# Moving the r*h remainder, the kept part of the state and x1 plus bias from GpSimd to VectorE and ScalarE

## What was changed

The remainder of r*h (`rh_lo`) and the product with the old state (`keep`) go to VectorE, the factor 1-z (`kg`) to ScalarE as an activation with scale -0.5 and bias 0.5, x1 plus bias (`x1_bo`) to VectorE. GpSimd keeps the copy of x and the two inverse square roots. The lists of all engines are new; the set of matmuls is the same. Since `x1_bo` is now made with lag 1, the norm of x1 also waits for the sums with the bias of the pair before.

```diff
@@ -39,49 +39,48 @@
 
 
 TENSOR_ORDER = in_order("""
-    turn2:11+2 v:21+1 score:14+2 turn:12+2 turn2:12+2 score:15+2 wl:20+1 w:21+1 turn:13+2 wl:21+1
-    turn2:13+2 score:16+2 u:00 score:17+2 turn:14+2 ul:00 turn2:14+2 t:20+1 t:21+1 turn:15+2 turn2:15+2
-    u:01 turn:16+2 turn2:16+2 mix:13+2 ul:01 turn:17+2 turn2:17+2 a:00 mix:17+2 x1:00+1 spread:10+2 a:01
-    k:00+1 r:00 rl:00 r:01 q:00+1 rl:01 v:00 z:00 z:01 w:00 wl:00 v:01 w:01 wl:01 o:10+2 vv:00+1 ol:10+2
-    t:00 t:01 u:10 u:11 ul:10 score:00+1 score:01+1 a:10 score:02+1 turn:00+1 turn2:00+1 score:03+1 a:11
-    ul:11 score:04+1 turn:01+1 turn2:01+1 r:10 score:05+1 rl:10 turn:02+1 turn2:02+1 r:11 score:06+1
-    rl:11 turn:03+1 z:10 v:10 turn2:03+1 z:11 score:07+1 turn:04+1 turn2:04+1 w:10 x1:10+1 turn:05+1
-    wl:10 turn2:05+1 v:11 w:11 wl:11 q:10+1 turn:06+1 turn2:06+1 vv:10+1 turn:07+1 turn2:07+1 mix:03+1
-    t:10 t:11 k:10+1 mix:07+1 u:20 u:21 a:20 a:21 ul:20 spread:00+1 ul:21 r:20 rl:20 r:21 rl:21 o:00+1
-    v:20 z:20 score:10+1 score:11+1 w:20 ol:00+1 score:12+1 turn:10+1 turn2:10+1 score:13+1 z:21
-    turn:11+1
+    turn:13+2 turn2:13+2 score:17+2 t:20+1 turn:14+2 turn2:14+2 t:21+1 u:00 turn:15+2 turn2:15+2 u:01
+    turn:16+2 turn2:16+2 mix:13+2 turn:17+2 turn2:17+2 a:00 spread:10+2 mix:17+2 x1:00+1 a:01 ul:00
+    k:00+1 ul:01 q:00+1 r:00 rl:00 r:01 rl:01 z:00 z:01 v:00 w:00 wl:00 v:01 w:01 wl:01 vv:00+1 o:10+2
+    ol:10+2 t:00 t:01 u:10 u:11 ul:10 ul:11 score:00+1 score:01+1 a:10 score:02+1 turn:00+1 turn2:00+1
+    a:11 score:03+1 score:04+1 turn:01+1 turn2:01+1 r:10 r:11 rl:10 turn:02+1 rl:11 turn2:02+1 v:10
+    score:05+1 turn:03+1 turn2:03+1 z:10 score:06+1 turn:04+1 turn2:04+1 score:07+1 z:11 x1:10+1 w:10
+    wl:10 turn:05+1 v:11 w:11 turn2:05+1 wl:11 q:10+1 turn:06+1 turn2:06+1 vv:10+1 t:10 turn:07+1
+    turn2:07+1 mix:03+1 t:11 k:10+1 u:20 u:21 a:20 a:21 ul:20 mix:07+1 ul:21 r:20 spread:00+1 rl:20 r:21
+    rl:21 z:20 v:20 o:00+1 ol:00+1 score:10+1 score:11+1 v:21 score:12+1 turn:10+1 turn2:10+1 score:13+1
+    z:21 w:20 turn:11+1 turn2:11+1 score:14+1 wl:20 w:21 turn:12+1 wl:21 turn2:12+1 score:15+1
+    score:16+1
 """)
 SCALAR_ORDER = in_order("""
-    pT:16+2 pT:17+2 a_hi:00 x1T_hi:00+1 sc:10+2 a_hi:01 k_hi:00+1 r_tanh:00 rh_hi:00 oT_hi:10+2
-    q_hi:00+1 r_tanh:01 rh_hi:01 z_tanh:00 z_tanh:01 cand:00 cand:01 hT_hi:00 hT_hi:01 h_hi:00 h_hi:01
-    exp:00+1 exp2:00+1 exp:01+1 a_hi:10 exp2:01+1 pT:00+1 exp:02+1 a_hi:11 exp2:02+1 pT:01+1 exp:03+1
-    exp2:03+1 pT:02+1 r_tanh:10 r_tanh:11 exp:04+1 exp2:04+1 rh_hi:10 z_tanh:10 pT:03+1 exp:05+1
-    rh_hi:11 exp2:05+1 pT:04+1 x1T_hi:10+1 exp:06+1 exp2:06+1 exp:07+1 exp2:07+1 pT:05+1 z_tanh:11
-    cand:10 cand:11 q_hi:10+1 pT:06+1 pT:07+1 hT_hi:10 hT_hi:11 h_hi:10 h_hi:11 k_hi:10+1 a_hi:20
-    a_hi:21 sc:00+1 x_hi:00 oT_hi:00+1 xT_hi:00 x_hi:01 xT_hi:01 r_tanh:20 r_tanh:21 rh_hi:20 rh_hi:21
-    exp:10+1 exp2:10+1 exp:11+1 exp2:11+1 pT:10+1 exp:12+1 z_tanh:20 exp2:12+1 pT:11+1 exp:13+1
-    z_tanh:21 exp2:13+1 pT:12+1 cand:20 exp:14+1 exp2:14+1 cand:21 pT:13+1 exp:15+1 exp2:15+1 pT:14+1
-    exp:16+1 exp2:16+1 pT:15+1 exp:17+1 exp2:17+1
+    exp:15+2 exp2:15+2 pT:14+2 exp:16+2 exp2:16+2 pT:15+2 exp:17+2 exp2:17+2 pT:16+2 pT:17+2 a_hi:00
+    sc:10+2 x1T_hi:00+1 a_hi:01 k_hi:00+1 r_tanh:00 r_tanh:01 q_hi:00+1 z_tanh:00 rh_hi:00 rh_hi:01
+    kg:00 z_tanh:01 oT_hi:10+2 cand:00 kg:01 cand:01 hT_hi:00 hT_hi:01 h_hi:00 h_hi:01 exp:00+1
+    exp2:00+1 exp:01+1 exp2:01+1 a_hi:10 pT:00+1 a_hi:11 exp:02+1 exp2:02+1 pT:01+1 exp:03+1 r_tanh:10
+    exp2:03+1 pT:02+1 exp:04+1 exp2:04+1 pT:03+1 r_tanh:11 rh_hi:10 exp:05+1 rh_hi:11 z_tanh:10
+    exp2:05+1 pT:04+1 x1T_hi:10+1 exp:06+1 z_tanh:11 kg:10 cand:10 exp2:06+1 kg:11 exp:07+1 pT:05+1
+    cand:11 q_hi:10+1 pT:06+1 exp2:07+1 hT_hi:10 pT:07+1 hT_hi:11 h_hi:10 h_hi:11 k_hi:10+1 a_hi:20
+    a_hi:21 x_hi:00 x_hi:01 xT_hi:00 sc:00+1 r_tanh:20 xT_hi:01 r_tanh:21 oT_hi:00+1 rh_hi:20 z_tanh:20
+    rh_hi:21 kg:20 exp:10+1 exp2:10+1 exp:11+1 exp2:11+1 pT:10+1 exp:12+1 exp2:12+1 z_tanh:21 kg:21
+    pT:11+1 cand:20 exp:13+1 exp2:13+1 cand:21 pT:12+1 exp:14+1 exp2:14+1 pT:13+1
 """)
 VECTOR_ORDER = in_order("""
-    mask:17+2 mask2:17+2 y1:20+1 inverse:10+2 norm1:20+1 x1T_lo:00+1 a_lo:00 a_lo:01 norm2:00+2 rh:00
-    oT:10+2 q_lo:00+1 rh:01 oT_lo:10+2 k_lo:00+1 m:00 h_new:00 m:01 h_new:01 hT_lo:00 vb:00+1 hT_lo:01
-    h_lo:00 h_lo:01 mask:00+1 mask2:00+1 mask:01+1 mask2:01+1 mask:02+1 mask2:02+1 mask:03+1 a_lo:10
-    mask2:03+1 a_lo:11 mask:04+1 mask2:04+1 mask:05+1 rh:10 rh:11 mask2:05+1 mask:06+1 mask2:06+1
-    mask:07+1 mask2:07+1 x1T_lo:10+1 y2:10+2 m:10 h_new:10 m:11 norm2:10+2 h_new:11 h_lo:10 h_lo:11
-    q_lo:10+1 vb:10+1 hT_lo:10 k_lo:10+1 hT_lo:11 inverse:00+1 a_lo:20 a_lo:21 oT:00+1 oT_lo:00+1
-    x_lo:00 rh:20 x_lo:01 rh:21 xT_lo:00 xT_lo:01 mask:10+1 mask2:10+1 mask:11+1 mask2:11+1 mask:12+1
-    mask2:12+1 mask:13+1 mask2:13+1 y2:00+1 mask:14+1 mask2:14+1 mask:15+1 mask2:15+1 m:20 h_new:20
-    mask:16+1 m:21 mask2:16+1 h_new:21
+    inverse:10+2 norm1:20+1 a_lo:00 oT:10+2 x1T_lo:00+1 a_lo:01 k_lo:00+1 rh:00 rh:01 rh_lo:00 rh_lo:01
+    norm2:00+2 oT_lo:10+2 keep:00 m:00 keep:01 q_lo:00+1 h_new:00 m:01 h_new:01 vb:00+1 hT_lo:00
+    hT_lo:01 h_lo:00 h_lo:01 mask:00+1 mask2:00+1 mask:01+1 mask2:01+1 mask:02+1 mask2:02+1 a_lo:10
+    mask:03+1 mask2:03+1 a_lo:11 y2:10+2 mask:04+1 mask2:04+1 rh:10 mask:05+1 mask2:05+1 rh:11 mask:06+1
+    mask2:06+1 rh_lo:10 rh_lo:11 mask:07+1 mask2:07+1 x1T_lo:10+1 keep:10 norm2:10+2 m:10 keep:11
+    h_new:10 m:11 h_new:11 hT_lo:10 q_lo:10+1 h_lo:10 h_lo:11 k_lo:10+1 x1_bo:00+1 inverse:00+1 hT_lo:11
+    x1_bo:10+1 a_lo:20 vb:10+1 a_lo:21 x_lo:00 xT_lo:00 oT:00+1 x_lo:01 rh:20 xT_lo:01 rh:21 oT_lo:00+1
+    rh_lo:20 rh_lo:21 mask:10+1 mask2:10+1 mask:11+1 mask2:11+1 mask:12+1 keep:20 mask2:12+1 mask:13+1
+    y2:00+1 keep:21 mask2:13+1 mask:14+1 m:20 mask2:14+1 mask:15+1 h_new:20 mask2:15+1 m:21 mask:16+1
+    h_new:21 mask2:16+1 mask:17+1 mask2:17+1 y1:20
 """)
 POOL_ORDER = in_order("""
-    x1_bo:00+2 rh_lo:20+1 rh_lo:21+1 x1_bo:10+2 kg:20+1 npow2:00+2 keep:20+1 kg:21+1 keep:21+1 npow:20+1
-    rh_lo:00 rh_lo:01 kg:00 keep_x:00 keep:00 kg:01 keep:01 rh_lo:10 rh_lo:11 kg:10 keep:10 kg:11
-    keep:11 npow2:10+2
+    npow2:00+2 npow:20+1 npow2:10+2 keep_x:00
 """)
 DMA_ORDER = in_order("""
-    k_sh:00+1 q_sh:00+1 k_st:00+1 q_st:00+1 xload:00 q_sh:10+1 k_sh:10+1 q_st:10+1 k_st:10+1 store:00+2
-    store:10+2
+    k_sh:00+1 q_sh:00+1 k_st:00+1 q_st:00+1 xload:00 store:00+2 store:10+2 q_sh:10+1 k_sh:10+1 q_st:10+1
+    k_st:10+1
 """)
 
 
@@ -127,6 +126,7 @@
         mask = sb("mask", [P, C, N])
         ident = sb("ident", [P, P])
         power = sb("power", [P, C * PAIR])
+        half = sb("half", [P, 1])
         raw_bias = sb("raw_bias", [P, 7, C])
         bias_r, bias_z, bias_v = sb("bias_r", [P, C]), sb("bias_z", [P, C]), sb("bias_v", [P, C])
         bias_q = sb("bias_q", [P, C])
@@ -624,6 +624,12 @@
                     wait_ge(act, h_new, nth(i, G, C * (s - 1) + c))
                     nc.scalar.activation(z_tanh[:, c, :], gate_bank[c][:], ACT.Tanh,
                                          bias=bias_z[:, c:c + 1], scale=0.5).then_inc(z_tanh_made, 1)
+                if name == "kg":
+
+                    act.wait_ge(z_tanh_made, one)
+                    wait_ge(act, h_new, nth(i, G, C * (s - 1) + c))
+                    nc.scalar.activation(kept[:, c, :], z_tanh[:, c, :], ACT.Identity, bias=half[:],
+                                         scale=-0.5).then_inc(keep_made, 1)
                 if name == "cand":
                     act.wait_ge(v_prod, one)
                     nc.scalar.activation(gate_bank[2 + c][:], gate_bank[2 + c][:], ACT.Tanh,
@@ -678,7 +684,7 @@
                     act.wait_ge(oT_made, batch)
                     copy(flat(oT_hi), flat(oT), oT_hi_made)
 
-            GATED = ("a_hi", "r_tanh", "rh_hi", "z_tanh", "cand", "hT_hi", "h_hi", "xT_hi", "x_hi")
+            GATED = ("a_hi", "r_tanh", "rh_hi", "z_tanh", "kg", "cand", "hT_hi", "h_hi", "xT_hi", "x_hi")
 
             def body(pairs):
                 for name, a, b, lag in plan:
@@ -726,6 +732,7 @@
                                             ALU.subtract).then_inc(lo_ready, 1)
 
             nc.vector.memset(power[:], -0.5)
+            nc.vector.memset(half[:], 0.5)
             for c in range(C):
                 split_xT(0, c)
             for n in range(C):
@@ -763,6 +770,14 @@
                     nc.vector.scalar_tensor_tensor(out=rhT[:, c, :], in0=r_tanh[:, c, :], scalar=1.0,
                                                    in1=h_old(), op0=ALU.add,
                                                    op1=ALU.mult).then_inc(rh_made, 1)
+                if name == "rh_lo":
+                    dve.wait_ge(rh_hi_made, one)
+                    rest(rhT_lo[:, c, :], rhT[:, c, :], rhT_hi[:, c, :], rh_lo_made)
+                if name == "keep":
+                    dve.wait_ge(keep_made, one)
```

(38 more changed lines are left out.)

## The computation

```python
h = x
for _ in range(3):
    av = concat([adj @ h, adj @ h])
    z = sigmoid(lin(av, w3_w, w3_b) + lin(h, u3_w, u3_b))
    r = sigmoid(lin(av, w4_w, w4_b) + lin(h, u3_w, u3_b))
    hv = tanh(lin(av, w5_w, w5_b) + lin(r * h, u5_w, u5_b))
    h = (1.0 - z) * h + z * hv
x1 = layernorm(x + h)
q, k, v = (x1 @ W + b, split into 8 heads of 32)
attn = softmax(q k^T / sqrt(32) + (1 - adj) * -1e9)
out = layernorm(x1 + (attn v) @ Wo + bo)
```

## Baseline

| what | value |
|---|---|
| time, median of 3 | 1453.29 us (1452.51 to 1456.38) |
| profiled execution | 1451.78 us, its span 1450.0 us |
| busy: TensorE, VectorE, ScalarE, GpSimd | 1367.3, 961.0, 903.9, 429.9 us |
| TensorE idle, 0 to 120 us | 29.6 us |
| TensorE idle, 120 to 1350 us | 30.3 us |
| TensorE idle, 1350 to 1450 us | 22.8 us, granted clock 0.56 to 0.74 from 1380 us on |
| GpSimd: factor 1-z; its product with the state; x1 plus bias | 96 of 623 ns; 64 of 1288 and 32 of 1452 ns; 32 of 1524 ns |
| ScalarE: a rounded part of 128x512 | 591 ns |
| VectorE: normalization for the output, 128x256; for x1, 128x256 | 64 of 651 ns; 64 of 409 ns |

### Profiler output for the unedited kernel

The page is one execution under the profiler, slowest core; times in us unless marked ns, Lnnn a source line. Parts: engine busy times, 40 slices in busy tenths (PEclk is TensorE's granted clock), DMA queues, the critical chain, the costliest instruction groups (busy, mean ns, idle before and its releaser), DMA issues.

```text
span 1450.0 us, 28284 instructions
## 1 busy us (share of the span) xinstructions
PE 1367.3 (94%) x8832; PEld 1146.8 (79%) x8832; DVE 961.0 (66%) x2477; ACT 903.9 (62%) x2191; POOL 429.9 (30%) x390
## 2 busy tenths in 40 slices
PE   5889999999999999999999999999999999999887
PEld 4668787887878788787878878787887878788665
DVE  3455857667685766768576676867667686766743
ACT  3447666576666657666665766666666665666643
POOL 1233223223322332332233234223323322332200
PEclk9999999999999999999999999999999999999975
DMA  4102122211212221121222212222121222212100
GB/s 130 37 21 64 34 73 59 71 45 37 63 47 72 58 64 48 34 63 51 72 58 55 54 35 63 54 72 58 44 61 36 63 57 72 58 42 59 37 8 15
DMA packets 66850, 77.82 MB, mean 54 GB/s; under 512 B 14336, under 2 KB 43776, under 8 KB 66816
## 3 DMA queue, kind: packets, MB, share of 16 engines
q1 hardware_dynamic: 66816, 77.39, 19.9%
HBM read 21.77 MB, written 8.39 MB: 21 GB/s over the span
## 4 chain that ended last, share of the span: by engine, by line
PE 68%; DVE 11%; issue 10%; ACT 9%; DMA 1%; DVEq 0%; SPq 0%; ACTq 0%; POOL 0%; POOLq 0%
PE gate_bank L363 42%; PE turn_bank L516 6%; PE score_bank L363 3%; PE mix_bank L532 3%; PE turn_bank L363 3%; PE score_bank L498 3%; ACT stage L664 3%; PE gate_bank L433 2%; DVE move L770 2%; DVE hT_lo L696 2%; PE mix_bank L363 2%; DVE hT L777 2%; ACT hT_hi L579 1%; PE score_bank L451 1%; DVE stage L855 1%
## 5 line engine op out<-in xcount | busy, mean ns | idle before, releaser
L934 POOL TENSOR_TENSOR rhT_lo<-rhT,rhT_hi 128x512 fp32r<-128x512 f32 x96 | 135.6, 1418 | 737.8 <-ACT rhT_hi L579 737.7
L664 ACT ACTIVATE stage<-stage,neg_max 128x256 f32<-128x256 f32 x512 | 254.6, 500 | 88.2 <-DVE neg_max L855 88.2
L855 DVE CUSTOM_DVE_ANT_0 stage<-score_bank,mask 128x256 f32<-128x256 f32 x512 | 196.8, 419 | 116.0 <-ACT stage L664 77.0
L363 PE MATMUL gate_bank<-aT_hi,w_hi 128*128 128x512 f32 x576 | 236.5, 411 | 8.0 <-ACT aT_hi L579 5.9
L363 PE MATMUL gate_bank<-aT_hi,w_lo 128*128 128x512 f32 x576 | 228.3, 396 | 0.0
L579 ACT ACTIVATE probsT<-turn_bank 128x512 f32<-128x512 f32 x256 | 151.6, 592 | 77.9 <-PE turn_bank L516 77.8
L363 PE MATMUL gate_bank<-aT_lo,w_hi 128*128 128x512 f32 x576 | 181.6, 396 | 0.0
L516 PE MATMUL turn_bank<-ident,stage 128*128 128x128 f32 x1024 | 174.5, 283 | 3.3 <-ACT probsT L579 2.6
L516 PEld LDWEIGHTS turn_bank<-ident,stage 128*128 128x128 f32 x1024 | 126.8, 144 | 33.7 <-issue 6.2
L363 PEld LDWEIGHTS gate_bank<-aT_hi,w_hi 128*128 128x128 f32 x576 | 108.9, 189 | 28.7 <-ACT aT_hi L579 6.6
L770 DVE SCALAR_TENSOR_TENSOR move<-z_tanh,gate_bank 128x512 f32<-128x512 f32 x96 | 65.7, 684 | 92.4 <-ACT gate_bank L629 92.4
(11 more groups left out here) (132 smaller groups left out, 3236.7 us busy)
## 6 DMA issues: line engine op xcount, KB each, us to landing
k_stack<-kT_hi SPq DMA_DIRECT2D x240, 64.0 KB, 2.0
q_stack<-qT_hi SPq DMA_DIRECT2D x240, 64.0 KB, 2.0
xT_in<-xT SPq DMA_DIRECT2D x34, 256.0 KB, 3.3
x_in<-x SPq DMA_DIRECT2D x34, 256.0 KB, 3.6
out<-y SPq DMA_DIRECT2D x32, 256.0 KB, 2.2
k_stack<-kT_lo SPq DMA_DIRECT2D x120, 64.0 KB, 2.0
q_stack<-qT_lo SPq DMA_DIRECT2D x120, 64.0 KB, 2.0
stage<-w4T SPq DMA_DIRECT2D x1, 512.0 KB, 6.8
```

The costliest lines, as they stand in the source:

```text
L363: last = nc.tensor.matmul(psum, left_at(left[l], c), right_at(right[r], c), start=(start and n == 0), stop=(stop and n == wanted[-1]), ski ...
L664: nc.scalar.activation(probs[:, h % 2, n, :], neg_scores[:, h % 2, n, :], ACT.Exp, scale=-1.0, bias=neg_max[b][:, h, n:n + 1], accum_out=s ...
L855: nc.vector.tensor_tensor_reduce(out=neg_scores[:, h % 2, n, :], in0=score_bank[h % 2][:, n * N:(n + 1) * N], in1=mask[:, n, :], scale=1.0 ...
L934: nc.gpsimd.tensor_tensor(rhT_lo[:, c, :], rhT[:, c, :], rhT_hi[:, c, :].bitcast(f32), ALU.subtract).then_inc(rh_lo_made, 1)
```

## On the chip

The kernel now needs 2.3% less time.

The changed kernel took 1418.54 us (median of 4, 1417.1 to 1421.03), the kernel before 1452.9 us beside it: a ratio of 0.9768, 95% interval 0.9736 to 0.980. That is 34.4 us less. The prediction, 1443 us in a range of 1425 to 1461, had the side right and the size wrong: the gain was forecast as 10 us and is over three times that. The profiled execution took 1419.21 us, its span is 1417.2 us.

A forecast was written before the change was run, and what follows sets the result against it. TensorE was taken to bound the kernel. Some 8 us at most from state waits, a few from mask waits and 2 or 3 from first steps, against longer mask queues, were taken as 10 us net: 1443 us, range 1425 to 1461.

The forecast's parts named there:

- The prices of the moved work: Added busy time: 153 us on VectorE (683 ns each), 57 us on ScalarE (some 600 ns each); ends near 1040 and 960.
- The return on VectorE: State update and loaded input's remainder fall to about 690 ns, giving back 60 us; perhaps 15 more at the normalization.
- the waits for the state: TensorE's 33 waits for the new state, ready 0.26 us sooner each: some 8 us at most.
- a few microseconds: Shorter VectorE queues may take this much from TensorE's 19.9 us wait of the scores for masks.
- 10 us net: Whole-kernel gain taken after setting the masks' longer queue against the gains on the path.
- only idle time can be won: Matmuls unchanged, so only TensorE's 83 us idle is winnable, 30 of it between 120 and 1350 us.
- The rival: Added VectorE and ScalarE work delays masks and exponentials; score wait grows by half, about 1465 us; slower by over 0.3%: 0.19.
- masks now stand behind more operations: Counted against the gain: masks queue later in VectorE's fixed order; no separate size given.
- Latency of the moved pieces: On the path: remainder of r*h ready 0.7 us sooner, kept part 0.6 us, new state 0.26 us.

## Looking back

### Why the prediction was right in direction and wrong in size

**The main cause.** Two things together made the kernel 34.4 us faster. First, GpSimd's operations no longer stretch VectorE's: the state update went from 954 to 687 ns and the remainder of the loaded input from 1712 to 685 ns, and TensorE's waits for masks and for the new state went from 19.9 and 12.2 us to 0.2 and 1.3 us. When GpSimd was given unused operations of the old sizes back, VectorE's durations came back (952 and 1716 ns with the old lists) and the kernel took 1535.85 us instead of 1448.63; in the changed kernel the same work made 1532.51 us of 1418.54. That shows what the stretch does and not its price in the kernel before, since the moved pieces on VectorE are stretched with the rest. Second, the new lists (the fixed order of pieces on each engine) place both the old and the moved pieces. Four kernels show how the two interlock: before 1452.9 us; the four pieces on their new engines, slipped into the old lists, 1448.63; the pieces left on GpSimd under the new lists 1434.44; both 1418.54. Neither part's worth can be stated without the other: the new engines bring 4.3 us under the old lists and 15.9 us under the new ones. The 4.3 us are themselves two opposite parts: with the factor 1-z left on GpSimd, the three pieces on VectorE bring 25.6 us under the old lists, and the factor's 96 operations on ScalarE took 20.7 us of that back.

**The prices of the moved work: right.** VectorE was forecast near 1040 us busy and ScalarE near 960; they have 1028.8 and 955.9. The return on VectorE was forecast as 60 us plus 15 us, and is (954 - 687) x 96 + (1712 - 685) x 34 + (651 - 409) x 64 ns = 76 us. In that sum one loss is missing: the r*h product of the later steps went from 690 to 851 ns as a mean, 10 us more. In 13 of the 16 pairs one such product now runs beside the copy of x, which stayed on GpSimd (timelines of VectorE and GpSimd in the changed kernel):

```profile
541.85 1.50 DVE L770 SCALAR_TENSOR_TENSOR rhT<-r_tanh,hT 128x512 f32<-128x512 f32 x1
...
541.75 1.05 POOL L954 COPY y<-x_in 128x1024 f32<-128x1024 f32 x1
```

The factor on ScalarE takes 718 ns and not the 600 assumed.

**Where it failed: what the return is worth.** The prediction took 8 us from the waits for the state and "a few microseconds" from those for masks, and came to 10 us net. The step that was missing is to look at what stood behind the longest stretched operation. In the kernel before, two remainders of the loaded input ran from 752.05 for 3.47 us, directly ahead of the masks for which TensorE then waited 1.33 us. They were 2 x 1.03 = 2.1 us too long, more than the whole wait; so the mask wait had to be set down as gone, and not as shortened. That is 1.33 us x 15 pairs = 20 us where the forecast had a few, the largest single part of the 24 us by which it fell short. It measured 19.9 us before and 0.2 us after. The sum had the right 2.1 us in it and spread it over the kernel as busy time. The 20 us are not sure to come, though. With the remainder of r*h alone on VectorE the mask wait fell by 14.8 us and the kernel only from 1452.9 to 1450.54 us: GpSimd's sums with the bias now met the output normalization (864 ns instead of 651), and the wait for the new state grew by 13.7 us.

**Where it failed: only idle time can be won.** TensorE's busy time fell by 11.5 us, which the prediction held for fixed. In the kernel before, the four matmuls that begin at 754.30 come 0.12 us apart (four in 0.64 us, of which 0.28 us is the last one's own duration), so the next could have begun at 754.77; it began at 756.27, which is 1.50 us later, while the row shows 1.33 us idle. The busy time covers 0.17 us of this stop, since the last matmul's own duration reaches that far beyond the spacing. Only part of the fall is explained so. Of the 11.5 us, 5.4 lie in the 15 repeated periods (1237.40 to 1232.05 us), 2.6 ahead of them, and 3.5 behind them, where the granted clock is 0.68 before and 0.73 after. TensorE's named waits are three per pair before and two after, and one stop less gives 0.17 of the 0.42 us that its busy time fell per pair over the four periods above. What makes up the rest was not measured.

**The rival: half true.** The strongest way to the slower side was that added work on VectorE and ScalarE delays masks and copies of the probabilities. With the old lists this happened: the wait for the copies rose from 2.6 to 19.1 us, and with the factor alone left on GpSimd it was 2.6 us again and the kernel took 1427.93 us instead of 1448.63. The new lists hold it at 8.4 us. The prediction counted the lists only as a risk ("masks now stand behind more operations"); they are worth 18.5 us with all the work still on GpSimd. In them the remainder of the loaded input meets no GpSimd operation (685 ns), and the waits for masks and for the new state are 0.2 and 1.4 us.

**Latency of the moved pieces: not on the path before.** The prediction put on the path that the remainder of r*h is ready 0.7 us sooner and the kept part 0.6 us sooner. In the kernel before, nobody waited for them: from the first pair on, the only waits that a GpSimd result ended were VectorE's for the two inverse square roots, 7.4 and 1.6 us. In other arrangements such waits do appear. With the new lists and the pieces on GpSimd, TensorE waited 4.0 us in all for the remainder of r*h, and VectorE 14.8 us for the kept part. How much of the last 15.9 us is this and how much the remaining stretch (the state update at 867 ns there, the output normalization at 612 ns) was not separated.

**The notes on the chip.** The Trainium skill, page "SBUF — State Buffer", section "SBUF: two separate sides", has a lock on a port pair that VectorE and GpSimd share: a VectorE operation in a two-port mode, or one with two SBUF inputs against a GpSimd operation that reads SBUF, cannot share it with GpSimd's, and the one that starts second waits for the end of the other. The traces agree. In the changed kernel the r*h product that began 0.10 us after GpSimd's copy ended 0.55 us behind it and took 1.50 us instead of 0.69. In the kernel before, the two remainders of r*h and the two of the loaded input took 3.84 us from the first start to the last end (751.68 to 755.52); one after another they would take 2 x 1.29 + 1.3 = 3.9 us. And the remainders with one input in PSUM stayed at 689 and 687 ns before and after, while those with both inputs in SBUF moved between 685 and 1716 ns. In which mode the normalization runs, which reads one SBUF tensor and per-partition scalars and was stretched too (409 to 1069 ns), no run shows.

### What to carry to other kernels

Where an operation's mean is well above that of the same size elsewhere on its engine, find in the timeline what runs beside it and what stands behind it in its engine's list: if a wait of the bounding engine ends there and is shorter than the excess, moving the neighbour is worth that whole wait, as long as the operations that stay make no new meeting: one piece moved by itself took 14.8 us out of one wait, put 13.7 us into another and gained 2.4 us. In a kernel of fixed lists, moving work and placing it are one change: the same four pieces gave 4 us or 16 us depending on the lists, and 96 operations of 0.7 us ahead of an urgent copy cost 21 us. Try to leave the short pieces where they are first: moving three of the four under the old lists already gave 25.6 us.

### What the runs showed that had not been expected

Unused work that kept GpSimd busy for 31 to 32% of the time cost 87 us (four pieces on new engines, old lists) and 114 us (the changed kernel), 6 to 8% of the kernel. TensorE's clock, which is at its full level in the steady windows of the kernels before and after, fell with it: the mean granted clock was 0.954 instead of 0.977 and 0.971 instead of 0.981, and TensorE's busy time 1405.6 us instead of 1372.2 and 1398.3 instead of 1355.8. How much of the 87 and 114 us is the clock was not separated. With the old lists and unused work, TensorE stood still for 3.7 us once per pair; windows and timeline behind one such stop:

```profile
core 0: us, PE busy (x) PEld busy (x) DVE busy (x) ACT busy (x) POOL busy (x), PEclk, DMA share, GB/s
617.00:620.40 3.40, 0.00 (x0) 0.00 (x0) 3.40 (x8) 0.25 (x1) 1.63 (x1) 1.00 0.00 0
620.40:623.20 2.80, 2.63 (x11) 2.20 (x12) 2.27 (x15) 2.80 (x12) 0.00 (x0) 0.71 0.00 0
```

```profile
622.02 0.63 PE L366 MATMUL gate_bank<-aT_hi,w_hi 128*128 128x512 f32 x1
622.45 0.63 PE L366 MATMUL gate_bank<-aT_hi,w_lo 128*128 128x512 f32 x1
```

The granted clock fell to 0.71 as a mean over the next 2.8 us, and matmuls of 512 columns came 0.43 us apart instead of 0.23: the 1.2 GHz level for a stretch, then the 2.4 GHz level again. In the kernel before, with stops of 1.33 us, the granted clock is 1.00 in the steady windows.
